# Two graph layers on eight cores: the later loads issued when both first weights have landed

## The chip, the cores and the metric

The kernel runs on all 8 cores of one Trainium2 chip. Each core takes 2 of the 16 graphs of the batch, and the cores exchange nothing. Cores 0 to 3 are one die, cores 4 to 7 the other. The metric is the device time of the slowest core, in microseconds (us): the median of several runs.

## The reference

For each graph, `x` is 512 nodes by 256 features, `adj` is 512 by 512. Two layers follow each other, each behind a layer norm and a ReLU, each with a residual:

```python
h = jnp.maximum(_layernorm(x, axis=-1), 0.0)
# layer 0
query = einsum('bnd,od->bno', h, Wq_w) + Wq_b
keyt  = einsum('bnd,od->bno', h, Wk_w) + Wk_b
value = einsum('bnd,od->bno', h, Wv_w) + Wv_b
weight = adj * exp(einsum('bqd,bkd->bqk', query, keyt))
weight = weight / sum(weight, axis=2, keepdims=True)
x = x + einsum('bqk,bkd->bqd', weight, value)
h = jnp.maximum(_layernorm(x, axis=-1), 0.0)
# layer 1
q, k = split(h @ Wqk, 2, axis=-1);  v = h @ Wv
agg = einsum('bij,bjd->bid', adj, k * mask[:, :, None])
w = inv_scale * mask * einsum('bid,bid->bi', q, agg)
x = x + softmax(w, axis=1)[:, :, None] * v
```

Everything is float32. The kernel multiplies in a float32 form of TensorE on high and low parts of each operand, which is why most tiles come as a pair (`hTh` and `hTl`, `Ph` and `Pl`).

## The kernel before, in words

One program per core handles a first and a second graph. Nodes lie in tiles of 128 rows (T = 4), features in 2 blocks of 128 (KD = 2). There is no planner: each engine has its instructions written out in order, and semaphores tie the engines together. The order on each engine interleaves the two graphs, so that TensorE has work of one graph while the other engines prepare the other.

The start, which the change touches, goes like this.

- SyncE (SP) and ScalarE (ACT) each have a queue of DMAs, which share the core's 16 DMA engines. SP issues the half of the first graph's `x` with tiles 2 and 3 (line 177), ACT the other half (line 321). When the identity matrix is there (`const_ready`), SP issues `wq_sb`, 262 KB (line 179), and ACT `wk_sb`, 256 KB (line 323). Both add 16 to the semaphore `w0_landed`, so that 32 means that both landed.
- SP then waits (line 180) and issues everything else that the kernel loads, in this order: `wvT_sb` (256 KB), `x_in` of the second graph (512 KB, here called x1), `wqkT_sb` (512 KB), `bv_all` (128 KB), `adjT_in` of the first graph (1 MB), then its mask and its `adj_in`, and the same for the second graph. These are called the followers below.
- TensorE (PE) first runs 19 warm-up multiplications of `ones` by `ones` (line 815, 38 records), then waits for `w0_landed` at 32 (line 820), multiplies the two weights into M0 (x8 of line 638), transposes the normalised first graph (line 656), and goes on without a planned pause: scores' projection, values, scores of the first graph, transposes of the second graph's normalised x (line 645), its projection, the weighted values, and so on.
- VectorE (DVE) takes the statistics of the first graph's x (line 391), and after M0's low part and other small work those of x1. From them follow, by way of GpSimd's power (line 213) and `nmr` (line 418), the four `xn` tiles that ACT normalises (line 265), which PE's second transposes need.
- The first graph's exponentials are multiplied by `adjT_in` on DVE (`weigh`, line 460), which waits for that load. On DVE `weigh(first, 0)`, `weigh(first, 1)` and `P_low(first, 0)` stand ahead of `hT_low(second, ...)` (line 429), and on ACT `P_high(first, 0)` (line 295) stands ahead of `hT_high(second, ...)` (line 276). PE's projection of the second graph (line 862) waits for both: for `hTh` before it begins, for `hTl` at line 690.

The wait of the change and the two that the weights release:

```python
            sp.wait_ge(x_landed[0][1], DMA)        # line 180, SP
            ...
            pe.wait_ge(w0_landed, 2 * DMA)         # line 820, PE
            ...
                if t == 0:
                    dve.wait_ge(adjT_landed[n.number], DMA)   # line 459, DVE, in weigh
```

Of the kernel before, what the change touches and what calls it, by code (L numbers as in the profile page):

```python
# [16 lines left out]
DMA = 16  # L17
# [12 lines left out]
def graph_layers_kernel(nc, x, adj, adjT, nodemask, wq_cols, wk, wvT, bv, wqkT, wv1, out):  # L30
# [16 lines left out]
    with ExitStack() as ctx:  # L47
# [3 lines left out]
        def sem(name):  # L51
            return ctx.enter_context(nc.semaphore(name))
# [76 lines left out]
        x_landed = [[sem(f"x_landed0{part}") for part in "ab"], [sem("x_landed1")]]  # L129
# [3 lines left out]
        w0_landed, wqk_landed = sem("w0_landed"), sem("wqk_landed")  # L133
# [41 lines left out]
        @block.sync  # L175
        def _(sp):
            sp.dma_start(x_in[0][:, X_PARTS[1]], x_rows[0][:, X_PARTS[1]]).then_inc(x_landed[0][1], DMA)
            sp.wait_ge(const_ready, 3)
            sp.dma_start(wq_sb[:], wq_cols).then_inc(w0_landed, DMA)
            sp.wait_ge(x_landed[0][1], DMA)  # L180
            sp.dma_start(wvT_sb[:], wvT.rearrange("(k p) d -> p k d", p=P)).then_inc(wv_landed, DMA)
            sp.dma_start(x_in[1][:], x_rows[1]).then_inc(x_landed[1][0], DMA)
            sp.dma_start(wqkT_sb[:], wqkT.rearrange("(k p) d -> p k d", p=P)).then_inc(wqk_landed, DMA)
            sp.dma_start(bv_all[:], bv.rearrange("(a d) -> a d", a=1).to_broadcast([P, D])).then_inc(bv_landed, DMA)
            sp.dma_start(adjT_in[0][:], adjT_rows[0]).then_inc(adjT_landed[0], DMA)
            for i in range(B):
                if i > 0:
                    sp.dma_start(wv1_sb[:], wv1.rearrange("(k p) d -> p k d", p=P)).then_inc(wv1_landed, DMA)
                    sp.dma_start(adjT_in[i][:], adjT_rows[i]).then_inc(adjT_landed[i], DMA)
                sp.dma_start(mask_all[i][:], nodemask[i:i + 1, :].to_broadcast([P, N])).then_inc(mask_landed[i], DMA)  # L190
                sp.dma_start(adj_in[i][:], adj_rows[i]).then_inc(adj_landed[i], DMA)


            stores = 0

            def store(n, tiles):
                sp.dma_start(out_rows[n.number, :, tiles], x1[n.number][:, tiles]).then_inc(stored, DMA)
                return stores + 1

            for tiles in slice(0, 2), slice(2, 3), slice(3, 4):  # L200
                sp.wait_ge(y_by_pool, tiles.stop)
                stores = store(first, tiles)
            for tiles in slice(0, 2), slice(2, 3), slice(3, 4):
                sp.wait_ge(y_by_dve, tiles.stop)
                stores = store(second, tiles)
            sp.wait_ge(stored, stores * DMA)
# [738 lines left out]
```

## Time and profile before

| what | value |
|---|---|
| time, median of 3 runs | 80.17 us (80.1 to 80.43) |
| time of the profiled execution | 80.22 us |
| its span, slowest core (core 2) | 78.2 us |
| spans of all cores | 77.7 to 78.2 us |
| PE busy | 73.2 us, 94% of the span |
| DVE, ACT, POOL busy | 54.4, 32.1, 23.8 us |
| granted TensorE clock, core 2 | 1.000 |

The span runs from the first to the last instruction of a core; the profiled execution's time is 2.0 us more than its span, for what lies around it. The table of engines in the profile says how long each worked, the chain of waits which work followed which up to the end, the timeline when each instruction began, how long it took, and (in brackets) how long its engine had been idle before it and what ended that. For a DMA the timeline shows the issue; how long the data took from issue to landing stands in the list of DMA issues.

### The profile page before, as it was taken

How to read it: one execution, taken by the hardware profiler on the slowest of the kernel's cores; microseconds unless marked ns; L12 is line 12 of the kernel's file. 1: busy time of each engine (PE TensorE's matmuls, PEld its weight loads, DVE VectorE, ACT ScalarE, POOL GpSimd, SP SyncE). 2: the span in 40 equal slices, each digit the busy share in tenths (PEclk: the TensorE clock that was granted, in tenths of full speed). 3: DMA queues.
4: the chain of work that ended last, by engine and by line, in shares of the span. 5: the costliest groups of instructions: out<-in, count | busy, mean ns of one | idle time of the engine just before them, and what ended most of it. 6: DMA issues, size and time to landing. Idle time of an engine off the chain costs nothing.

```text
span 78.2 us, 1228 instructions; the slowest of 8 cores (77.7 to 78.2 us)
## 1 busy us (share of the span) xinstructions
PE 73.2 (94%) x444; PEld 65.4 (84%) x444; DVE 54.4 (70%) x154; ACT 32.1 (41%) x61; POOL 23.8 (30%) x27
## 2 busy tenths in 40 slices
PE   4999599999999999999999999999999999999930
PEld 4999489899788899999978889998888868899920
DVE  0098209998989945999876998498898470953540
ACT  0600338297999809002569884000055340305300
POOL 4026000031796000000589999200700000307300
PEclk9999999999999999999999999999999999999999
DMA  0879996699999985420000000000000000000573
GB/s 10 258 114 257 350 194 146 152 308 326 199 236 320 338 247 158 157 76 0 0 0 0 4 0 0 0 0 8 0 0 0 0 0 0 0 0 0 201 240 95
DMA packets 6101, 8.59 MB, mean 110 GB/s; under 512 B 336, under 2 KB 3536, under 8 KB 6096
## 3 DMA queue, kind: packets, MB, share of 16 engines
q1 hardware_dynamic: 5680, 8.00, 35.9%
q10 hardware_dynamic: 416, 0.52, 2.8%
q8 instruction: 3, 0.05, 0.3%
q14 instruction: 2, 0.02, 0.1%
HBM read 7.48 MB, written 1.05 MB: 109 GB/s over the span
## 4 chain that ended last, share of the span: by engine, by line
PE 84%; DMA 9%; POOL 1%; DVE 1%; issue 1%; POOLq 0%
PE ps L638 79%; DMA wk_sb<-wk 9%; PE ps L645 3%; PE ps L656 1%; DVE x L628 1%; POOL ident L240 0%; PE ps L806 0%; PE ps L810 0%; PE ps L802 0%; POOL ones L236 0%; POOL ident L237 0%; PE ps L847 0%; POOLq L240 0%; POOL neg_half L238 0%; POOLq L939 0%
## 5 line engine op out<-in xcount | busy, mean ns | idle before, releaser
L213 POOL TENSOR_TENSOR rstd<-ve,neg_half 128x4 f32<-128x4 f32 x3 | 3.5, 1177 | 27.2 <-DVE ve L404 27.2
L229 POOL TENSOR_TENSOR adj_in<-adj_in,mask_all 128x512 f32<-128x512 f32 x8 | 10.1, 1295 | 1.0 <-DVE xn L424 1.0
L815 PE MATMUL ps<-ones 128*128 128x128 f32 x38 | 7.2, 377 | 1.0 <-POOL ones L236 1.0
L638 PE MATMUL ps<-vh,Ph 128*128 128x258 f32 x32 | 7.9, 282 | 0.0
L638 PE MATMUL ps<-vl,Ph 128*128 128x256 f32 x32 | 7.9, 281 | 0.0
L815 PEld LDWEIGHTS ps<-ones 128*128 128x128 f32 x38 | 7.0, 289 | 1.0 <-POOL ones L236 1.0
L234 POOL TENSOR_TENSOR x<-sv,x 128x256 f32<-128x256 f32 x4 | 2.9, 736 | 14.2 <-ACT sv L317 14.1
L638 PE MATMUL ps<-hTh,sTh 128*128 128x512 f32 x16 | 6.5, 405 | 0.0
L460 DVE TENSOR_TENSOR ps<-ps,adjT_in 128x512 f32<-128x512 f32 x8 | 5.4, 695 | 1.4 <-ACT ps L291 1.4
L638 PE MATMUL ps<-hTl,sTh 128*128 128x512 f32 x16 | 6.3, 394 | 0.0
L638 PEld LDWEIGHTS ps<-vh,Ph 128*128 128x128 f32 x32 | 6.1, 190 | 0.0
L482 DVE CUSTOM_DVE_ANT_0 w_products<-ps,adj_in,mask_scaled 128x512 f32<-128x512 f32 x8 | 5.7, 747 | 0.6 <-PE ps L638 0.6
L638 PEld LDWEIGHTS ps<-vl,Ph 128*128 128x128 f32 x32 | 6.0, 188 | 0.0
L638 PE MATMUL ps<-hTh,sTl 128*128 128x512 f32 x16 | 6.0, 394 | 0.0
L271 ACT ACTIVATE xn<-x,nmr,rstd 128x256 f32<-128x256 f32 x4 | 2.2, 593 | 8.7 <-DVE nmr L418 8.7
L291 ACT ACTIVATE ps<-ps,e_row 128x512 f32<-128x512 f32 x8 | 5.2, 661 | 1.2 <-PE ps L638 1.1
L464 DVE TENSOR_TENSOR Pl<-ps,Ph 128x512 fp32r<-128x512 f32 x8 | 5.4, 686 | 0.2
L220 POOL TENSOR_TENSOR x_in<-x_in,bv_all 128x1024 f32<-128x1024 f32 x2 | 4.8, 2400 | 2.2 <-DVE wqkl L561 2.2
L295 ACT ACTIVATE Ph<-ps 128x512 fp32r<-128x512 f32 x8 | 4.8, 598 | 0.7 <-DVE ps L460 0.7
L265 ACT ACTIVATE xn<-x_in,nmr,rstd 128x256 f32<-128x256 f32 x5 | 2.9, 595 | 5.3 <-DVE nmr L524 4.6
L391 DVE BATCH_NORM_STATS2 st<-x_in 128x6 f32<-128x256 f32 x8 | 2.9, 415 | 3.0 <-DMA x_in<-x 3.0
L286 ACT ACTIVATE vh<-ps 128x512 fp32r<-128x512 f32 x4 | 2.4, 592 | 6.2 <-PE ps L638 6.2
(140 smaller groups left out, 201.0 us busy)
## 6 DMA issues: line engine op xcount, KB each, us to landing
adjT_in<-adjT SPq DMA_DIRECT2D x2, 1024.0 KB, 15.5
adj_in<-adj SPq DMA_DIRECT2D x2, 1024.0 KB, 17.2
x_in<-x SPq DMA_DIRECT2D x1, 512.0 KB, 6.5
wqkT_sb<-wqkT SPq DMA_DIRECT2D x1, 512.0 KB, 9.8
mask_all<-nodemask SPq DMA_DIRECT2D x2, 256.0 KB, 16.1
out<-x SPq DMA_DIRECT2D x2, 256.0 KB, 2.7
out<-x SPq DMA_DIRECT2D x4, 128.0 KB, 2.2
wq_sb<-wq_cols SPq DMA_DIRECT2D x1, 262.0 KB, 5.9
```

What stands on the lines that cost most here:

```text
L213: nc.gpsimd.tensor_tensor(rstd[:], ve[:], neg_half[:], ALU.pow).then_inc(rstd_sem, 1)
L220: nc.gpsimd.tensor_tensor(x_in[n.number][:], x_in[n.number][:], bv_all[:].rearrange("p (o d) -> p o d", o=1).to_broadcast([P, T, D]), ALU. ...
L229: nc.gpsimd.tensor_tensor(adj_t, adj_t, mask_all[n.number][:], ALU.mult).then_inc(adjm_ready, 1)
L234: nc.gpsimd.tensor_tensor(x1_t, sv[:, t], x1_t, ALU.add).then_inc(y_by_pool, 1)
L265: nc.scalar.activation(xn[:, t], x_in[n.number][:, t], ACT.Identity, bias=nmr1[:, t:t + 1], scale=rstd1[:, t:t + 1]).then_inc(xn_by_act, 1)
L291: nc.scalar.activation(score_bank(t), score_bank(t), ACT.Exp, bias=e_row[:, t:t + 1]).then_inc(exp_ready, 1)
L295: nc.scalar.activation(Ph[:, t], score_bank(t), ACT.Identity).then_inc(ph_ready, 1)
L460: nc.vector.tensor_tensor(score_bank(t), score_bank(t), adjT_in[n.number][:, t], ALU.mult).then_inc(p_ready, 1)
L464: nc.vector.tensor_tensor(Pl[:, t], score_bank(t), f32(Ph[:, t]), ALU.subtract).then_inc(pl_ready, 1)
L482: nc.vector.tensor_tensor_reduce(out=w_products[:, t], in0=ps[:, BANK_S2[n.number][t]], in1=adj_in[n.number][:, t], scale=mask_scaled[:, n ...
L638: mm = nc.tensor.matmul(out_ap, stationary, moving, start=begins and i == 0, stop=ends and i == len(pairs) - 1)
L815: nc.tensor.matmul(ps[:, BANK_WARM, 0:P], ones[:], ones[:], start=True, stop=True)
```

## The change

SP's wait ahead of the followers is on another semaphore: instead of the half of x that SP itself loaded, it is now both first weights. No instruction is added, removed or put in another order on any engine; the wait at line 180 is the only difference.

```diff
--- before
+++ after
@@ -177,7 +177,7 @@
             sp.dma_start(x_in[0][:, X_PARTS[1]], x_rows[0][:, X_PARTS[1]]).then_inc(x_landed[0][1], DMA)
             sp.wait_ge(const_ready, 3)
             sp.dma_start(wq_sb[:], wq_cols).then_inc(w0_landed, DMA)
-            sp.wait_ge(x_landed[0][1], DMA)
+            sp.wait_ge(w0_landed, 2 * DMA)
             sp.dma_start(wvT_sb[:], wvT.rearrange("(k p) d -> p k d", p=P)).then_inc(wv_landed, DMA)
             sp.dma_start(x_in[1][:], x_rows[1]).then_inc(x_landed[1][0], DMA)
             sp.dma_start(wqkT_sb[:], wqkT.rearrange("(k p) d -> p k d", p=P)).then_inc(wqk_landed, DMA)
```

## Rows read from the trace of the kernel before

**Rows 1.** The chain that ended last, core 2: start us, us, what.
```profile
1.69 7.30 DMA wk_sb<-wk
9.04 2.00 PE ps L638 x8
```

**Rows 2.** Timeline, core 2: start, us, engine, line, operation, [idle before <-releaser].
```profile
1.00 7.18 PE L815 MATMUL ps<-ones 128*128 128x128 f32 x38 [1.00 <-POOL ones L236]
3.96 0.38 SPq L181 DMA_DIRECT2D wvT_sb<-wvT  x1
...
9.04 2.00 PE L638 MATMUL ps<-wq_sb,wk_sb 128*128 128x257 f32 x8 [0.86 <-DMA wk_sb<-wk]
```

**Rows 3.** Page, DMA issues of the weights, core 2: KB, us from issue to landing.
```profile
wq_sb<-wq_cols SPq DMA_DIRECT2D x1, 262.0 KB, 5.9
...
wk_sb<-wk ACTq DMA_DIRECT2D x1, 256.0 KB, 7.3
```

**Rows 4.** Timeline, PE's first weight product in cores 3, 5 and 6.
```profile
8.20 1.90 PE L638 MATMUL ps<-wq_sb,wk_sb 128*128 128x257 f32 x8
...
8.25 2.00 PE L638 MATMUL ps<-wq_sb,wk_sb 128*128 128x257 f32 x8 [0.30 <-DMA wk_sb<-wk]
...
8.59 2.00 PE L638 MATMUL ps<-wq_sb,wk_sb 128*128 128x257 f32 x8 [0.25 <-DMA wk_sb<-wk]
```

**Rows 5.** Spans and granted clock of three cores.
```profile
core 2: 78.2 us, clock 1.000
...
core 5: 77.9 us, clock 1.000
core 6: 78.0 us, clock 1.000
```

**Rows 6.** Windows, core 2: stretch, length, PE PEld DVE ACT POOL busy, clock, DMA share, GB/s.
```profile
0.00:1.50 1.50, 0.50 (x2) 0.51 (x3) 0.15 (x4) 0.00 (x0) 0.73 (x8) 1.00 0.00 0
1.50:2.00 0.50, 0.50 (x4) 0.50 (x3) 0.00 (x0) 0.00 (x0) 0.16 (x1) 1.00 0.24 59
...
0.00:8.70 8.70, 7.18 (x38) 6.99 (x38) 4.12 (x24) 1.88 (x2) 2.48 (x10) 1.00 0.70 180
...
8.70:20.00 11.30, 10.96 (x68) 9.92 (x69) 7.72 (x24) 6.29 (x11) 1.01 (x1) 1.00 0.89 239
```

**Rows 7.** Windows, core 5.
```profile
0.00:8.70 8.70, 7.41 (x40) 7.20 (x41) 3.47 (x22) 1.28 (x1) 2.27 (x10) 1.00 0.67 153
...
8.70:20.00 11.30, 11.30 (x72) 10.11 (x71) 9.17 (x29) 7.69 (x14) 1.95 (x3) 1.00 0.99 246
```

**Rows 8.** First graph's adjT, issue and us to landing: core 2, then core 5.
```profile
6.84 0.50 SPq L185 DMA_DIRECT2D adjT_in<-adjT  x1
...
adjT_in<-adjT SPq DMA_DIRECT2D x1, 1024.0 KB, 13.5
...
7.16 1.28 SPq L185 DMA_DIRECT2D adjT_in<-adjT  x1
...
adjT_in<-adjT SPq DMA_DIRECT2D x1, 1024.0 KB, 14.1
```

**Rows 9.** Timeline, the first two weighings by adjT: core 2, then core 5.
```profile
21.74 1.30 DVE L460 TENSOR_TENSOR ps<-ps,adjT_in 128x512 f32<-128x512 f32 x2 [0.41 <-ACT ps L291]
...
21.31 1.30 DVE L460 TENSOR_TENSOR ps<-ps,adjT_in 128x512 f32<-128x512 f32 x2 [0.76 <-DMA adjT_in<-adjT]
```

**Rows 10.** Timeline, core 2, the low half of hT (second graph) and its use.
```profile
23.72 1.28 DVE L429 SCALAR_TENSOR_TENSOR hTl<-ps,hTh 128x512 fp32r<-128x512 f32 x2
...
26.02 0.62 PE L638 MATMUL ps<-hTl,M0h 128*128 128x512 f32 x2
```

**Rows 11.** Core 3: x1's issue, its us to landing, its first use on DVE.
```profile
5.55 0.47 SPq L182 DMA_DIRECT2D x_in<-x  x1
...
x_in<-x SPq DMA_DIRECT2D x1, 512.0 KB, 7.8
...
13.79 1.40 DVE L391 BATCH_NORM_STATS2 st<-x_in 128x6 f32<-128x256 f32 x4
```

## The prediction

> **What bounds the kernel now.** I read the chain of waits first. From 9.04 us to the last few instructions it is TensorE's own work, and ahead of that stands one transfer, wk, from 1.69 to 8.99 us [rows 1]. So the end of core 2 is the landing of the second weight plus an unbroken run of PE work, and time can only come from an earlier start of that run, or go to a hole that opens in it. The timeline of PE gives the size of the first: the warm-ups end at 1.00 + 7.18 = 8.18 us, and PE then idles 0.86 us for wk before its first product at 9.04 [rows 2]. The other cores' rows show that core 2 is the worst case: core 5 idled 0.30 us, core 6 0.25, core 3 not at all [rows 4]. The spans are 78.2 in core 2, 78.0 in core 6 and 77.9 in core 5 [rows 5], so the metric's slowest core is the one whose weights came last, and the next ones stand 0.2 and 0.3 behind it.
>
> Last I read the DMA side. The followers were issued from 3.96 us on, while wq and wk, issued at 1.7, took 5.9 and 7.3 us to land [rows 2, 3]. So they shared the DMA engines for the second half of the weights' flight. After that the load stream stays full: a DMA share of 0.89 in core 2 and 0.99 in core 5 from 8.7 to 20 us, at 239 and 246 GB/s [rows 6, 7]. The loads are thus a second bound that runs beside PE. Where it touches PE's path the view is DVE's first weighing by adjT: in core 5 it already waits for that load, 0.76 us [rows 9].
>
> **The gain.** The change takes the followers away from beside the weights. How early the weights then land no row shows. From below: not before all of x and both weights, 512 + 518 KB or 1.055 MB, have moved, and core 2 had moved 180 GB/s x 8.7 us = 1.57 MB by 8.7 us [rows 6], 0.51 MB of it followers. At the 239 GB/s of the full stream those are 2.1 us, so 6.9 us for core 2 at the earliest. From above: no gain at all, 8.99, if it is the small and slow start of the weights that sets the time and not the company. I take about 7.7. It matters little for the gain, because the warm-ups are the floor: anything before 8.18 gives core 2 the same 0.86 us, and core 5 and core 6 gain their 0.30 and 0.25. Without any new hole the slowest would be core 6 with 78.0 - 0.25 = 77.75 us, 0.45 us less than 78.2. The gain is bounded there by the warm-ups of the other cores, not by core 2's idle time.
>
> The Trainium skill bears on this in "DMA: Bandwidth & Descriptors", section "Queues, rings and completion order": each DMA engine takes turns between the queues that have work, a packet at a time. By that rule wk, alone on ACT's queue, loses half its turns to SP's followers, and loses none with the change, as the 7.3 us of wk against the 5.9 of wq suggest [rows 3].
>
> **The cost.** SP's wait for the weights is in front of eleven loads, all that is left, and nothing else of SP's until the stores. The release moves from 3.96 us to about 7.7. What is lost is not those 3.7 us but the bytes that the followers had moved by the time their data would now begin to flow. From issue to data: x is issued at the start (0.7 us), no byte moves up to 1.50, and a few do from there to 2.0 (59 GB/s over the half) [rows 6], so about 1.0 us. Data of the followers would flow from about 8.7 us. By then core 2 had moved 1.57 - 1.055 = 0.51 MB of them, core 5 153 x 8.7 = 1.33, less 1.055, = 0.28 MB [rows 6, 7]. At the rates of the stretch behind it, 239 and 246 GB/s, that is a delay of 2.1 us for the stream in core 2 and 1.1 us in core 5. The delay stays in the stream because it is full behind 8.7. The unequal delays also make the cores more alike: those whose followers got ahead lose the most.
>
> The skill's page "DMA: Bandwidth & Descriptors", section "Latency and other measured facts", puts the first byte of a load from SP or ACT at about 0.6 us. By it the delay would be 0.4 us smaller and the stall below with it; the rows' 1.0 us is what I use.
>
> Now each consumer. adjT of the first graph lands in core 2 at 6.84 + 13.5 = 20.3 us and in core 5 at 7.16 + 14.1 = 21.3 [rows 8]. With the delay: 22.4 in both. The weighing that wants it starts at 21.74 in core 2, released by ACT's exponential, 0.41 us idle before; in core 5 its wait of 0.76 us less the same 0.41 is 0.35 of lateness, so its data would have been wanted at 20.95 [rows 9]. With PE's earlier start these become 20.9 and 20.65. The lateness is 22.4 - 20.9 = 1.5 us in core 2, and 22.4 - 20.65 = 1.75 in core 5.
>
> Behind that weighing on DVE stand weigh 1, P_low 0 and then hT_low of the second graph, which ends at 23.72 + 1.28 = 25.00, and whose first use on PE is at 26.02 [rows 10]. That is 1.0 us of slack, and the same lateness runs on ACT through P_high and hT_high. So PE gets a hole of 1.5 - 1.0 = 0.5 us in core 2 and 0.75 in core 5. Behind it PE's own order sets the time again. Core 2: 78.2 - 0.86 + 0.5 = 77.85. Core 5: 77.9 - 0.30 + 0.75 = 78.35. A core like 6, which gains 0.25 and has a delay between the two, lands near there too.
>
> The other followers: x1 is latest in core 3, 5.55 + 7.8 = 13.35 against a use at 13.79 [rows 11], 0.4 us of room. Core 3 gains nothing at the start (no idle there [rows 4]), and I put its delay below core 5's 1.1, as its weights landed about as early and its followers started as late; so a lateness of some 0.5 us, which costs at most that. Core 3 is a fast core and this does not make it the slowest. wvT goes first in the stream and keeps up; wqkT and bv have uses between those of x1 and adjT; the second graph's loads are used far later than they land. I cost these at nothing; what hides them is that they are queued around x1 and adjT, which are late first. A hole of 0.5 us in PE is covered in none of this by a clock change: the 0.86 us hole of before leaves the granted clock at 1.00 [rows 2, 6].
>
> **The sum.** Gain at the slowest core 0.45 us (78.2 to 77.75), then holes that bring the slowest back to 78.35: +0.15 us on the span. The profiled execution took 80.22 us, 0.05 over the median of the runs: 80.22 + 0.15 - 0.05 = 80.3 us. Within 0.5% of 80.17, that is from 79.77 to 80.57, is what a measurement of this kernel can't tell from no change.
>
> **The rivals.**
>
> *adjT decides, slower.* The same mechanism, larger: the slowest of eight cores counts, and the landing of the first graph's adjT varies by about 1 us between two cores here. If the weights land at 8.2 instead of 7.7, the stream moves 0.5 us later with no less gain; if in one core the stream then also has the bad luck of core 5, its hole is 0.75 + 0.5 to 0.75 + 1.0 us. It decides from the point where adjT lands more than 1.2 us + 1.0 us after its exponential, 22.9 us or so in core 5. Span 78.9 to 79.4, time 80.8 to 81.3; I price it at 80.9. For it: core 5 waits already [rows 9]. Against it: cores with less start delay, and a stream with nothing else beside it may run faster than 240 GB/s.
>
> *The weights don't come earlier, slower.* Own followers may not be what held them. Core 3 had its weights just at the end of its warm-ups, about 8 us [rows 4], though its followers were issued over 1 us later than core 2's (x1 at 5.55 [rows 11]), so with less company they still took until then. If the same holds everywhere, the release in core 2 is at 9.0 and the gain nil. The followers' data begin 1.3 us later than I took, so the delay is 2.1 + 1.3 = 3.4 us: adjT at 23.7 against 21.7 wanted, a hole of 2.0 - 1.0 = 1.0 us on 78.2. Time 80.22 + 1.0 - 0.05 = 81.2.
>
> *The late loads are hidden, faster.* The followers catch up, because the stretch up to 13 us is less crowded, or the weights land near 7.0 and the delay is below 1 us. Then adjT lands within 1.0 us of its exponential, no hole opens, and the time is 80.22 - 0.45 = 79.75, or 79.7 by the median. For it: the slack is 1.0 us and my lateness only 1.5 to 1.75.
>
> That the change doesn't do what it says can be left out: the wait is the only thing between SP and the followers.
>
> **How the numbers follow.** My forecast, gain and hole about cancel: 0.38. adjT decides: 0.26. The weights no earlier: 0.11. The loads hidden: 0.25. Slower by over 0.5% holds the second and third, 0.37; within 0.5% 0.38; faster 0.25. The range: the hidden case ends at 79.7 and a little below, the two slower ones reach 81.2 and leave a tail; 79.6 to 81.2. The forecast's own range is 79.8 to 80.6.
>
> **What would show it.** In the profile after, SP's issue of wvT stands at 7 to 8 us and PE's first product follows the warm-ups with almost no idle time: the gain. If wk lands after 8.2, the third case. The DMA share is near zero for about a microsecond after the weights: the gap. adjT's issue plus its time to landing gives 21.5 to 23 us. The weighing waits for the DMA of adjT in most cores, and PE has an idle entry released by hT's low or high part near 25 us. If that entry is missing in the slowest core, the forecast is too slow; if PE waits earlier, at the second graph's transposes, it was x1 or wqkT and my cost is on the wrong load.

## The result

The changed kernel is slower: 81.47 us (median of 4 runs, 81.17 to 83.56) against 80.25 us for the kernel before in the same measurement, a ratio of 1.013 (95% interval 1.009 to 1.018). Measured a second time on another chip it was 82.14 against 80.53 us, a ratio of 1.015 (1.009 to 1.021). My forecast was 80.3 us, no difference that can be measured. The time lies outside the range too (79.6 to 81.2).

The first profile of the changed kernel fell into a disturbed execution (one core at 81.5 us and a lower clock), so the rows below are of the second measurement's, which was not. Its page begins:

```profile
span 80.1 us, 1228 instructions; the slowest of 8 cores (79.0 to 80.1 us)
...
PE 73.8 (92%) x444; PEld 64.9 (81%) x444; DVE 54.5 (68%) x154; ACT 32.1 (40%) x61; POOL 23.7 (30%) x27
```

| | before | changed |
|---|---|---|
| time of the profiled execution, us | 80.22 | 82.07 |
| slowest core's span, us | 78.2 | 80.1 |
| PE, DVE, ACT busy, us | 73.2, 54.4, 32.1 | 73.8, 54.5, 32.1 |

The engines do the same work; the span is longer by waits. The list of PE's waits for core 2, the slowest (engine, line, released by; us in total, times, longest), says where:

```profile
PE ps L638 <- DVE sTl L440: 0.7, 1, 0.7
PE ps L645 <- ACT xn L265: 0.4, 1, 0.4
PE ps L638 <- DMA wk_sb<-wk: 0.3, 1, 0.3
PE ps L638 <- ACT hTh L276: 0.3, 1, 0.3
```

Before, the only entry of this list behind the warm-ups' was wk, 0.86 us [rows 2]. It is down to 0.3, and three new ones stand beside it: at the first graph's scores, at the second graph's transposes, at the second graph's projection. The timeline of core 2 gives the places, and beside them what each is fed by:

```profile
8.21 0.38 SPq L181 DMA_DIRECT2D wvT_sb<-wvT  x1
8.23 2.00 PE L638 MATMUL ps<-wq_sb,wk_sb 128*128 128x257 f32 x8 [0.34 <-DMA wk_sb<-wk]
8.63 0.47 SPq L182 DMA_DIRECT2D x_in<-x  x1
9.14 0.51 SPq L183 DMA_DIRECT2D wqkT_sb<-wqkT  x1
10.24 0.43 SPq L185 DMA_DIRECT2D adjT_in<-adjT  x1
15.79 1.41 DVE L391 BATCH_NORM_STATS2 st<-x_in 128x6 f32<-128x256 f32 x4 [1.78 <-DMA x_in<-x]
17.63 1.06 ACT L336 ACTIVATE wqkh<-wqkT_sb 128x1024 fp32r<-128x1024 f32 x1 [1.92 <-DMA wqkT_sb<-wqkT]
18.68 0.47 PE L638 MATMUL ps<-hTh,sTh 128*128 128x512 f32 x1 [0.70 <-DVE sTl L440]
22.37 1.06 PE L645 MATMUL ps<-ident,xn 128*128 128x128 f32 x8 [0.37 <-ACT xn L265]
24.10 1.30 DVE L460 TENSOR_TENSOR ps<-ps,adjT_in 128x512 f32<-128x512 f32 x2 [1.70 <-DMA adjT_in<-adjT]
29.42 0.28 PE L638 MATMUL ps<-wqkh 128*128 128x256 f32 x1
```

The follower loads are released at 8.21 us instead of 3.96 [rows 2], PE's first product comes at 8.23 instead of 9.04: the gain, 0.8 us in this core, is there. Then DVE waits for x1, ACT for wqkT and DVE for adjT, where before only one core waited for one of them, adjT, by 0.35 us [rows 9]. The last row is the first product of the second layer's weights, the end of the stretch in which all of this happens. In the chain of waits of this core the load that decides stands by itself, from its issue to DVE's weighing:

```profile
10.24 13.77 DMA adjT_in<-adjT
...
24.10 0.71 DVE ps L460
```

The landmark at 29.42 us is, in core 2 before:

```profile
27.88 0.28 PE L638 MATMUL ps<-wqkh 128*128 128x256 f32 x1
```

From PE's first product to that one, 27.88 - 9.04 = 18.84 us before and 29.42 - 8.23 = 21.19 now. The stretch lost 2.35 us and the start gained 0.81: +1.54 by PE, +1.9 by the spans. PE's listed waits of the stretch add up to only 1.4 us; the rest is in start-to-start distances that show no idle time, since the rows of successive products overlap. So the loss of a stretch is better taken from two landmarks of PE than from its idle entries. PE's last product starts at 76.25 us instead of 74.77, so the path up to it lost 1.48 and the other 0.4 us of the span lie behind it, with the last stores (3.4 us before, 3.8 now); why they took longer I did not test.

### The profile page after: what moved, and what is told of

The parts are those of the page before. It is cut to its first block, busy times and chain, and to the rows that moved or that the text cites. A ratio compares the mean times of both kernels' runs of the same rounds, so it can differ in the third digit from the quotient of the medians.

```text
span 81.5 us, 1228 instructions; the slowest of 8 cores (76.7 to 81.5 us)
## 1 busy us (share of the span) xinstructions
PE 74.7 (92%) x444; PEld 65.6 (80%) x444; DVE 54.5 (67%) x154; ACT 32.2 (39%) x61; POOL 23.8 (29%) x27
## 4 chain that ended last, share of the span: by engine, by line
PE 63%; DMA 26%; SPq 2%; ACT 2%; DVE 1%; issue 1%; POOL 1%; POOLq 0%; DVEq 0%; ACTq 0%
PE ps L638 60%; DMA adjT_in<-adjT 18%; DMA wk_sb<-wk 8%; PE ps L645 2%; DVE ps L460 1%; ACT hTh L276 1%; ACT Ph L295 1%; SPq L183 1%; SPq L184 1%; DVE x L628 1%; SPq L182 1%; SPq L181 0%; POOL ident L240 0%; PE ps L806 0%; PE ps L810 0%
## 5 line engine op out<-in xcount | busy, mean ns | idle before, releaser
L815 PE MATMUL ps<-ones 128*128 128x128 f32 x38 | 6.3, 345 | 1.0 <-POOL ones L236 1.0
L815 PEld LDWEIGHTS ps<-ones 128*128 128x128 f32 x38 | 6.1, 258 | 1.0 <-POOL ones L236 1.0
L638 PE MATMUL ps<-hTh,M0h 128*128 128x512 f32 x8 | 3.8, 471 | 2.2 <-ACT hTh L276 2.2
```

Of the source, the lines that this page charges most:

```text
L638: mm = nc.tensor.matmul(out_ap, stationary, moving, start=begins and i == 0, stop=ends and i == len(pairs) - 1)
L815: nc.tensor.matmul(ps[:, BANK_WARM, 0:P], ones[:], ones[:], start=True, stop=True)
```

## The experiments

Each run's ratio is to runs of the kernel before on the same chip, with its 95% interval.

**The changed kernel again** (the profile above).

> The changed kernel once more, for an undisturbed profile and a tighter interval. In the profile after, the followers' data start near 8.7 us as forecast, but the load stream is then slower, and adjT of the first graph lands at 19.3 to 24.7 us. Both theories expect the same here: time 81.0 to 81.6 us, 1.0 to 1.7% over before; PE holes at the second graph's transposes (released by ACT's xn, 0.4 to 0.9 us) and at its projection (released by ACT's hTh, up to 2.2 us).

Measured: 82.14 us against 80.53, 1.015 (1.009 to 1.021). The ratio is as expected; the time is not, on a chip where the kernel before takes longer too. The holes are where they were expected, but at the transposes two are larger than the 0.9 us given: 1.27 us in core 7 and 1.62 in core 5.

**Without the wait for adjT.** The first graph's weighing reads `wvT_sb`:

```diff
-                if t == 0:
-                    dve.wait_ge(adjT_landed[n.number], DMA)
-                ... adjT_in[n.number][:, t], ALU.mult)
+                if t == 0 and n is second:
+                    dve.wait_ge(adjT_landed[0], DMA)
+                    dve.wait_ge(adjT_landed[1], DMA)
+                factor = adjT_in[1][:, t] if n is second else wvT_sb[:].rearrange("p k d -> p (k d)")
+                ... factor, ALU.mult)
```

> The changed kernel, but the first graph's weights are multiplied by wvT_sb in place of adjT_in (same shape, landed long before), so that this weighing no longer waits for the adjT load; every load is still issued. Theory A, adjT is what the slower kernel waits for: PE's hole at the projection of the second graph is gone, and the time falls to about 80.2 or below (before less the start gain, plus 0.4 to 0.9 us of holes at the transposes, which stay). Theory B, it is x1 and wqkT that cost and adjT's lateness only runs beside theirs: the time stays within 0.3 us of the changed kernel's, near 81.2.

Measured: 81.36 us against 80.53, 1.009 (1.006 to 1.012). PE's hole at the projection is gone, yet 0.9% of the 1.5% stay. Theory A as it stood is wrong, and so is B, as the time is 0.8 us below the changed kernel's and not within 0.3: adjT's lateness costs, some 0.6% (the two intervals, 1.009 to 1.021 and 1.006 to 1.012, overlap a little), but another stands right behind it. The core's timeline that shows it (core 5; line numbers are 2 higher in this kernel from the weighing on):

```profile
17.95 1.06 ACT L336 ACTIVATE wqkh<-wqkT_sb 128x1024 fp32r<-128x1024 f32 x1 [2.48 <-DMA wqkT_sb<-wqkT]
22.10 1.06 PE L647 MATMUL ps<-ident,xn 128*128 128x128 f32 x8 [1.47 <-ACT xn L265]
```

ACT stands 2.48 us for wqkT, although nothing needs wqkT soon: its high part is simply written ahead of the xn tiles of the second graph in ACT's order, and PE's transposes wait for those.

**The control.** The same edit on the kernel before.

> Control: the kernel before with the same replacement of adjT_in by wvT_sb in the first graph's weighing. In its profile the adjT load is late once, by 0.35 us in one core, inside 1.0 us of slack, so all theories expect no change: 80.0 to 80.3 us. If it is faster by over 0.3 us, the kernel before was paying for adjT in some executions as well, and the run of the changed kernel without it must be read against this one.

Measured: 80.57 against 80.53, 0.999 (0.996 to 1.001). No difference, as expected; adjT cost the kernel before nothing.

**Without the waits for adjT and wqkT.** On top of the edit above:

```diff
-            act.wait_ge(wqk_landed, DMA)
-            nc.scalar.activation(wqkh[:], wqkT_sb[:], ACT.Identity)
+            nc.scalar.activation(wqkh[:], x_in[0][:], ACT.Identity)
-            nc.vector.tensor_tensor(wqkl[:], wqkT_sb[:], f32(wqkh[:]), ALU.subtract)
+            nc.vector.tensor_tensor(wqkl[:], x_in[0][:], f32(wqkh[:]), ALU.subtract)
```

> The changed kernel; the first graph's weighing reads wvT_sb in place of adjT_in, and the high and low parts of wqkT are taken from the first graph's x_in in place of wqkT_sb (same shape, already there, not yet changed). Only x1 and wvT of the followers can then still hold PE in the first 30 us. It stands against the run without adjT alone, 0.9% over before. If wqkT's landing (up to 2.5 us of waiting on ACT, ahead of the xn tiles) holds PE's second transposes: time 80.3 to 80.8. If x1 holds them (DVE's statistics, late by 1 to 2 us against their place before): no change, 81.1 to 81.4.

Measured: 80.23 against 80.23, 1.000 (0.997 to 1.003). This kernel leaves the first graph's adjT and wqkT out of what it computes, and both waits with them. Against the run without adjT alone, 0.9% is gone with wqkT, slightly more than 80.3 us would have meant. That is wqkT's price once adjT no longer covers it. What is left of gain is spent on x1: its wait on DVE is still 2.07 us in core 3, the slowest of this profile, at 78.8 us against 76.9 in cores 4 and 6, which x1 reached in time.

**The release at wq alone.** wq has a semaphore of its own, and SP waits for that one only.

```diff
-            sp.dma_start(wq_sb[:], wq_cols).then_inc(w0_landed, DMA)
-            sp.wait_ge(w0_landed, 2 * DMA)
+            sp.dma_start(wq_sb[:], wq_cols).then_inc(wq_landed, DMA)
+            sp.wait_ge(wq_landed, DMA)
```

> SP's followers wait for wq alone (a semaphore of its own), not for wq and wk; PE still waits for both. wq lands 0.5 to 1.4 us ahead of wk in the trace before. Theory A2 (learned from the four runs so far: all landings of the stream move with its release, and PE pays in two places, x1/wqkT at the second graph's transposes and adjT at its projection): release near 7.2 us instead of 8.0, everything lands some 0.8 us earlier, time 0.4 to 0.8 us below the changed kernel's, about +0.7% on before. Theory C (the stream suffers because the queue runs dry, not because it starts late): the queue still has wk's packets in it at the release, so the stream is as fast as before and the time within 0.3% of before.

Measured: 81.15 against 80.23, 1.014 (1.007 to 1.021). Neither number came out. In this profile SP's release hardly moves: in core 3 it is at 7.79 us. With a semaphore of its own wq is seen to land only 0.2 us before wk, in every core. The lead of 0.5 to 1.4 us that the expectation counted on is not one that the list of DMA issues can show: in the other kernels both loads add to one semaphore, and the list takes the first 16 of its 32 arrivals for wq's, whichever load they came from. It shows such a lead in the changed kernel too (7.2 against 8.0 us in the mean), where no followers are under way. The queue also runs dry here as there: core 2 moves no data from 7.3 to 8.5 us. So this edit shifts nothing and tests neither theory. It is a repeat of the changed kernel in effect, with the same result.

**wvT and x1 as early as before, the rest late.**

```diff
+            sp.wait_ge(x_landed[0][1], DMA)
             sp.dma_start(wvT_sb[:], ...)
             sp.dma_start(x_in[1][:], ...)
+            sp.wait_ge(w0_landed, 2 * DMA)
             sp.dma_start(wqkT_sb[:], ...)
```

> wvT and x1 (768 KB) are issued when half of x has landed, as before; wqkT and all behind it wait for both weights, as in the changed kernel. Theory A2, late starts of each load count by themselves: x1's part of the cost goes (DVE's statistics no longer wait 4 us), wqkT's and adjT's stay smaller, since 768 KB are already through: time 80.4 to 81.0. Theory C, the dry queue: x1's packets bridge the wait, so nothing runs dry, and the time is that of before within 0.3%. If it is faster than before, the weights gain from having wqkT and later loads away.

Measured: 80.27 against 80.23, 1.001 (0.998 to 1.004). The loss is gone, and so is the gain: the first product comes at 8.85 us in two cores and 8.89 in a third again, and adjT still opens a hole in two cores. The number is the one that theory C, the dry queue, gave. Its mechanism is not shown by it: core 7 moved data all the time (61 GB/s in its lowest half microsecond), and yet only 166 GB/s from 8.7 to 20 us, and adjT landed at 23.6. Whether a dry queue makes the stream slower stays open.

**No wait at all for the followers.** SP's wait is dropped.

> SP issues all followers right behind wq, with no wait: the other end of the dose. Theory A2, the start of the stream counts: it starts at least as early as before, loads land 0 to 1 us earlier, and PE pays only where the weights land later for the company, at the start: wk at 9 to 10 us, time +0.3 to +1.5 us on before. If the time equals before's, the wait of before protects nothing, and followers beside the weights cost them nothing either.

Measured: 80.44 against 80.23, 1.003 (1.001 to 1.005). A loss of 0.2 us, just under the lower end of what the theory gave. In the slowest core the company shows (core 3 of this profile, line number one lower):

```profile
9.05 2.00 PE L637 MATMUL ps<-wq_sb,wk_sb 128*128 128x257 f32 x8 [1.21 <-DMA wk_sb<-wk]
```

So the dose goes like this: followers at 2.1 us, +0.3%; at 4.0 to 5.1, the kernel before; at 7.3 to 8.4, +1.3 to 1.5%. Of these three the two early ones are nearly alike, and the late one is not.

**wqkT moved out of the way, the late release kept.** adjT of the first graph is issued ahead of wqkT and bv, and wqkT's two parts are made where PE still needs them only later:

```diff
 SP:   wvT, x1, -wqkT, -bv, adjT0, +wqkT, +bv, ...
 ACT:  sT_high(first, 1), -wqkh, normalise1(second, 0), ..., P_high(first, 1), +wqkh, exp_scores(first, 2)
 DVE:  sT_low(first, 1), -wqkl, v_low(first, 0), ..., P_low(first, 1), +wqkl, weigh(first, 2)
```

> The changed kernel, with wqkT's place moved: SP issues adjT of the first graph ahead of wqkT and bv, ACT makes wqkT's high part behind P_high(first, 1) and DVE its low part behind P_low(first, 1), where TensorE still wants them only some 2 us later. Nothing is left out. Theory A3 (the run without adjT and wqkT equals before, the one without adjT alone is 0.9% over it: wqkT's wait on ACT ahead of the xn tiles is the largest part, adjT the second, x1 small): both causes go, 1.0 to 1.5% of the changed kernel's loss comes back, time within 0.4% of before. If instead something else of the late stream costs, it stays over 0.7% slower than before.

Measured: 80.95 against 80.15, 1.008 (1.005 to 1.010). About half of the loss came back, no more: "something else of the late stream costs" was the case, and it is x1. Core 6, the slowest, at 79.0 us, where adjT is no longer waited for by anyone:

```profile
7.89 2.00 PE L638 MATMUL ps<-wq_sb,wk_sb 128*128 128x257 f32 x8 [0.18 <-DMA wk_sb<-wk]
8.28 0.47 SPq L182 DMA_DIRECT2D x_in<-x  x1
15.70 1.41 DVE L391 BATCH_NORM_STATS2 st<-x_in 128x6 f32<-128x256 f32 x4 [2.03 <-DMA x_in<-x]
18.58 0.47 PE L638 MATMUL ps<-hTh,sTh 128*128 128x512 f32 x1 [0.95 <-DVE sTl L440]
22.27 1.06 PE L645 MATMUL ps<-ident,xn 128*128 128x128 f32 x8 [0.37 <-ACT xn L265]
28.77 0.28 PE L638 MATMUL ps<-wqkh 128*128 128x256 f32 x1
```

Core 0 of the same execution, in which x1 came in 4.6 us and not in 7.4, ends at 76.3 us. Its first product is at 7.42 us, 1.6 earlier than 9.04 in core 2 before, and its span 1.9 shorter than that core's: where no load is late the earlier start comes through in full. That is more than the prediction's 0.45 us allowed. It took the end of the warm-ups, 8.18 us in core 2, for a floor of the first product, and it is none. In core 2 of this execution they end at 7.02:

```profile
0.99 6.03 PE L815 MATMUL ps<-ones 128*128 128x128 f32 x38 [0.99 <-POOL ones L236]
7.30 2.00 PE L638 MATMUL ps<-wq_sb,wk_sb 128*128 128x257 f32 x8 [0.27 <-DMA wk_sb<-wk]
```

The same 38 products take 6.03 to 6.87 us in the eight cores here and 6.06 to 7.37 before; why they differ I did not test.

**The same with the release at wq alone, and the order on the kernel before.**

> The same reordering of wqkT and adjT, with SP's followers released by wq alone instead of by both weights (about 0.5 us earlier, wk's last packets still under way). Theory A3: x1's small hole shrinks too while the weights still land near 7.7 us: time 0.1 to 0.7% below before. If the early release brings the company back to wk, it equals before.

> Control: the kernel before, wait and all, with the same reordering. Its profile shows no PE hole by wqkT, adjT or x1, so the order alone should do nothing: within 0.3% of before. If it is faster, what the two kernels above gain belongs to the order and not to the later release.

Measured: 80.55 against 80.15, 1.005 (1.001 to 1.008), slower, where a gain was expected; and 80.18 against 80.15, 1.000 (0.998 to 1.002), as expected. The order alone does nothing. The release at wq alone again comes only 0.2 us before wk's landing, and x1 holds DVE for 1.9 us or more in three cores.

**The repeated reads last.** bv behind adjT of the first graph, both masks behind all loads.

> The changed kernel with the loads that read one row 128 times moved: bv behind adjT of the first graph, both masks behind everything. It is for the rate of the stream: after the change all cores moved 180 to 200 GB/s from 19 to 24 us where before they moved 230 to 300. If these repeated reads, met by all cores together, slow the stream, the rate in that stretch is back at 230 and over, and adj of the first graph lands by 27 us (before 26.3, changed 28.9 in the mean of the cores). If not, the rate stays near 190 GB/s. wqkT is as late as before in this kernel, so its time is expected at 80.8 to 81.4, a little better for an earlier adjT (128 KB less ahead of it).

Measured, in two executions only: 81.07 against 80.15, 1.010 (1.002 to 1.018). The windows of core 0 from 19 to 24 us, first before, then the changed kernel, then this one (last column GB/s):

```profile
19.00:24.00 5.00, 5.00 (x28) 4.09 (x27) 4.53 (x9) 4.81 (x10) 4.74 (x2) 1.00 1.01 327
```
```profile
19.00:24.00 5.00, 4.19 (x22) 2.95 (x22) 4.27 (x8) 4.79 (x10) 3.02 (x2) 1.00 0.75 167
```
```profile
19.00:24.00 5.00, 3.95 (x21) 3.10 (x22) 4.07 (x7) 4.67 (x11) 0.98 (x1) 1.00 1.05 363
```

In the mean of the eight cores these windows hold 272, 161 and 260 GB/s, and adj of the first graph lands at 26.3, 29.6 and 26.3 us. That is what was expected if the loads that read one row 128 times made the late stream slower, but it does not show it. Each figure is of one execution, and not on one chip. Three other profiles above have the changed kernel's order of loads and its late release, and they hold 186 GB/s (without adjT and wqkT), 196 (without adjT) and 219 (release at wq alone); four cores of this run stay at 198 to 214; and adj has the 256 KB of one mask less ahead of it. The kernel before has these loads in the same middle place and moves 272. What slows the late stream stays open.

**x1 alone early, the rest late, wqkT moved.**

```diff
+            sp.wait_ge(x_landed[0][1], DMA)
+            sp.dma_start(x_in[1][:], x_rows[1])
             sp.wait_ge(w0_landed, 2 * DMA)
             sp.dma_start(wvT_sb[:], ...)
-            sp.dma_start(x_in[1][:], x_rows[1])
```

> The kernel with wqkT moved and the late release (0.76% over before), but x1 alone is issued when half of x has landed, as before; wvT and all behind it wait for both weights. Theory A4, x1 is all that is left of the loss: PE has no hole at its first scores (DVE's sTl) nor at the second transposes (ACT's xn), the weights have only x1 for company and land near 8.0 us, and the time is 0.2 to 0.8% below before. Rival: x1's company holds the weights as all followers did (8.3 to 9 us); then gain and loss are both gone and it equals before. If it stays over 0.3% slower, x1 was not it.

Measured: 80.53 against 80.86, 0.996 (0.993 to 1.000). No core has a hole at the scores or the transposes any more. x1 was the rest of the loss. Part of the rival is true as well: the weights land at 8.6 us in the mean, not near 8.0, against 7.6 without x1 beside them, so the earlier start is spent. The chain of waits in its slowest core begins with wk again (all shares by line as the view gives them):

```profile
by line: PE ps L639 78.5%; DMA wk_sb<-wk 9.1%; PE ps L646 3.3%; PE ps L657 1.1%; DVE x L629 0.6%; issue 0.5%; POOL ident L241 0.4%; PE ps L807 0.4%; PE ps L811 0.3%; PE ps L803 0.3%; POOL ones L237 0.3%; POOL ident L238 0.2%; PE ps L848 0.1
```

In the changed kernel the same view had adjT second:

```profile
by line: PE ps L638 59.3%; DMA adjT_in<-adjT 17.2%; DMA wk_sb<-wk 8.1%; PE ps L645 2.2%; issue 1.4%; DVE ps L460 0.9%; ACT hTh L276 0.8%; ACT Ph L295 0.8%; SPq L183 0.6%; SPq L184 0.6%; DVE x L628 0.6%; SPq L182 0.6%; SPq L181 0.5%; POOL id
```

**wvT and x1 early, the rest late, wqkT moved.**

> The same with wvT and x1 both issued when half of x has landed (wvT ahead), all else behind both weights, and wqkT moved. Against the run with the same release but wqkT in its old place, which equalled before and showed PE holes of 1.1 and 1.5 us behind adjT in two cores: those holes should go. The weights land as there, 8.2 us in the mean, 8.85 in the last core, so the slowest core gains little: 0.0 to 0.4% below before by A4.

Measured: 80.53 against 80.86, 0.996 (0.994 to 0.999). The time is as expected, though the weights land later than that, at 8.65 us in the mean. These two are the only versions faster than both kernels, by 0.4%, and the traces do not say where it comes from: their first products start at 8.2 to 8.9 and 8.3 to 9.2 us, no earlier than the 8.2 to 9.0 of the kernel before on another chip. On this chip the kernel before takes 80.86 us, and there is no trace of it.

## Why the prediction was wrong

Two steps failed. The load stream came 2.8 to 3.6 us later and not 1.1 to 2.1, and two loads that were costed at nothing or nearly so, wqkT and x1, held PE as adjT did.

The runs give one rule for the loss of a core. Take three times from core 2 before: PE's first product at 9.04, DVE's statistics of x1 at 14.73, ACT's wqkh at 16.40 and the weighing at 21.74 [rows 2, 9].

```profile
14.73 1.40 DVE L391 BATCH_NORM_STATS2 st<-x_in 128x6 f32<-128x256 f32 x4
...
16.40 1.06 ACT L336 ACTIVATE wqkh<-wqkT_sb 128x1024 fp32r<-128x1024 f32 x1
```

So x1 is wanted 5.69 us behind the first product, wqkT 7.36 and adjT 12.70. A load's lateness is its landing less that. Below, from the changed kernel's profile shown above, lateness in us, and what the stretch from the first product up to the second layer's weights lost. (In cores 1 and 6 PE does not wait for the weights; its first product then starts 0.1 us later in the rows against all that follows, which is taken off.)

| core | x1 | wqkT | adjT | largest of x1 - 0.05, wqkT - 0.85, adjT - 0.75 | lost |
|---|---|---|---|---|---|
| 0 | 1.5 | 2.7 | 1.9 | 1.9 (wqkT) | 1.9 |
| 1 | 0.0 | 1.9 | 2.7 | 1.9 (adjT) | 1.9 |
| 2 | 1.8 | 2.0 | 3.1 | 2.3 (adjT) | 2.35 |
| 3 | 2.1 | 2.6 | 1.8 | 2.0 (x1) | 2.0 |
| 4 | 1.2 | 1.9 | 2.3 | 1.5 (adjT) | 1.55 |
| 5 | 1.0 | 3.0 | 2.5 | 2.2 (wqkT) | 2.2 |
| 6 | -1.5 | 1.5 | 2.9 | 2.1 (adjT) | 2.2 |
| 7 | 0.8 | 2.5 | 1.6 | 1.7 (wqkT) | 1.7 |

What is taken off each lateness is the load's slack, the time that it may be late before PE loses any. The three slacks are fitted (x1's from the moved-wqkT run: core 6 late by 15.70 - 13.58 = 2.1 us, lost 28.77 - 7.89 - 18.84 = 2.04). The loss is the largest of the three, not their sum, which is why each removal gave back only the distance to the next. It also means that a share per load depends on the order of removal: in core 2 adjT alone explains all of the 2.35 us.

The rule can be tried on the other traces, with the loads that the kernel in question waits for in this stretch, and no loss where none is later than its slack. There are 15 profiles, 120 cores. In 119 of them the loss comes out within 0.15 us, from none up to 2.35. The exception is core 6 of the first profile, at a granted clock of 0.979, which lost 4.6 us for 3.4.

By the steps of the prediction:

- *The bound* (a landing, then an unbroken PE run, with the load stream beside it as a second bound): right.
- *The gain*: the mechanism was right, the size and its floor were not. The weights land at 8.0 us in the mean and 8.36 at the latest here, 7.7 and 8.06 in the first profile, where I took 7.7. The latest first product came from 9.04 to 8.41. But the gain is not capped at 0.45 us by the warm-ups, as the span of 76.3 us above shows. The rows before could have said so: I called core 2's idle time the worst and looked at three other cores. Core 4 idled longer, as its warm-ups ended at 7.05. The comparison of wq's 5.9 us with wk's 7.3 can't show the company, for the reason given at the run with wq alone.

```profile
8.29 2.00 PE L638 MATMUL ps<-wq_sb,wk_sb 128*128 128x257 f32 x8 [1.24 <-DMA wk_sb<-wk]
```

- *Issue to data, about 1.0 us, so the followers' data from 8.7 us*: the 1.0 us was right; the data came 0.5 us later, from 9.2 us in core 2, as its weights landed at 8.2 and not at 7.7. Core 2 shows no byte from 8 to 9 us, with SP's issue at 8.21:

```profile
8.00:9.00 1.00, 0.77 (x4) 0.69 (x5) 0.58 (x3) 0.60 (x1) 0.14 (x1) 1.00 0.00 0
...
8.70:20.00 11.30, 10.57 (x67) 9.10 (x66) 6.75 (x23) 5.60 (x10) 1.01 (x1) 1.00 0.87 194
```

- *The delay of the stream, 1.1 to 2.1 us*: mis-sized, and the largest part of the miss. In the mean of the cores x1 lands at 14.7 instead of 11.95 us, wqkT at 17.8 instead of 14.4, adjT at 23.2 instead of 19.6: 2.8, 3.4 and 3.6 us. In core 2 adjT came 3.7 us later, where I had 2.1. I had divided the missing bytes by the rate of before and assumed that rate afterwards. The second row above says 194 GB/s where it was 239 [rows 6], at a DMA share of 0.87 against 0.89: as busy, and less moved (of the 11.3 us 0.5 are without data; over the rest it is 203). Why the late stream is slower stays open. With 2.1 us of delay, by the rule, adjT would still have decided in core 2, with a hole of 0.75 us, and wqkT would have stood behind it with 0.4; that is an estimate from core 2's landings before.
- *adjT*: the mechanism was right, its lateness was too small (1.5 and 1.75 us forecast for cores 2 and 5, 3.1 and 2.5 measured), and the slack is 0.75 us, not 1.0. Without its wait alone some 0.6% of the time came back. The weighing by adjT decides in four cores of the table, the slowest among them.
- *x1, "costs at most that"*: I gave it 0.4 us of room and looked at core 3 alone, since it is latest there. Measured from the first product, not the landing of one core, x1 has 0.05 us of slack behind DVE's turn for it, and DVE's turn comes 0.8 us earlier with PE's start. It decides in one core here and in the slow cores of every run with the late release that is without the other two.
- *wqkT and bv, "cost nothing; hidden around x1 and adjT, which are late first"*: this failed outright. I placed wqkT by its position in the queue and did not ask what stands behind its wait on ACT. There it blocks the four xn tiles that PE's transposes need, with a slack of 0.85 us, and it was late by 1.5 to 3.0 us in every core. It decides in three cores of the table, and with adjT out of the way its wait was worth 0.9% of the time. The prediction had named the sign of this: PE waiting at the second graph's transposes, and the cost on the wrong load.
- *The rivals*: the one that adjT decides, slower, at 80.9, was nearest in mechanism, though with about half of the loss (0.7 us against 1.2 to 1.6). That the weights don't come earlier gave 81.2, nearer in number, by luck: the first product refutes it. That the loads are hidden is refuted by the three waits.

## What to carry to other kernels

When a change moves the start of a stream of loads, list for every load in it the engine that waits for it and what stands behind that wait in the engine's order, with the slack of each, measured from one landmark; here the loss was the largest lateness over its slack. A load whose data is needed late can still be the one that costs, if the instruction that reads it is written early. A later start of a full stream delayed it here by more than the bytes missed over its rate, as the rate itself fell; I would not again take the rate of before for granted. And when two loads share a semaphore, the list of DMA issues can't tell which of them landed first.

## What the runs showed of the hardware

- The company of the followers cost the two weights little: both had landed at 8.3 us in the mean before, at 8.0 and 7.7 in the two profiles with the followers held until then, and at 8.6 with all of them right behind. The Trainium skill's page "DMA: Bandwidth & Descriptors", section "Queues, rings and completion order", has each engine take turns between queues; the direction agrees.
- From the followers' issue to their first data it took 1.0 us: in core 2 SP's issue was at 8.21 us, and the first data moved at 9.2.
- In the stretch from 19 to 24 us the cores moved 161 to 219 GB/s (each the mean of eight cores) in four executions with the changed kernel's loads and release, and 260 in one with three loads that read one row 128 times moved back. That the move did it is not shown.
- A PE wait that the profile lists as 0.95 and 0.37 us (core 6, wqkT moved) cost 2.04 us between two landmarks.
